# Interleaved partitions for the shifted field tiles, and 512-wide matmuls for the offset-16 part, in a compressed-interaction kernel

## What was changed

The shifted tiles and `x4` take the quarter q as the inner index of the partition: partition 4l + q. The repeated rows of `x4` are rotated by 4q instead, so tile t is one field further on for every t, a partition's tiles are adjacent in the scratch tensor, and each of the four loads writes every fourth partition. The scratch tensor gets half a copy more, stored by a third DMA. The offset-16 part takes its two operands from a tile `x16` of its own (64 rows x two column halves of 512, two DMAs of 256 KB) in place of eight DMAs of quarters; its product, rounding and rest are 512 wide instead of 256, and TensorE reads them in two 512-wide matmuls instead of eight 256-wide ones. The field offsets of the tables come with the ids in one load. In the head, `xs_hi` of chunk 0 is loaded ahead of chunk 1's tiles, and both `xq` after them. The weights are laid out to match.

```diff
@@ -38,28 +38,29 @@
 PAIRS = PAIRS0 + PAIRS1
 ODD = 0
 XQR = 4
-def build(nc, table, ids, first_row, dense_t, w0a, w0b, w16, w1, w2, bias_cin, b2, wt1a, wt1b, bt1,
+ROWS = 2 * F + F // 2
+def build(nc, table, ids, dense_t, w0a, w0b, w16, w1, w2, bias_cin, b2, wt1a, wt1b, bt1,
           wt2, bt2, wt3, ones_in, mask_in, signs_in, y_out):
-    scratch = nc.dram_tensor("x_fields", (NCH, 2 * F, C), F32).ap()
+    scratch = nc.dram_tensor("x_fields", (NCH, ROWS, C), F32).ap()
     with ExitStack() as ctx:
         def sb(name, shape, dt=F32):
@@ -74,8 +75,7 @@
-        ids_sb = sb("ids_sb", [P, NCH, NBQ], I32)
-        first_row_sb = sb("first_row_sb", [P, 1], I32)
+        ids_sb = sb("ids_sb", [P, NCH * NBQ + 1], I32)
         rows_sb = sb("rows_sb", [P, NCH, NBQ], I32)
         rows_now = sb("rows_now", [P, KC, NBQ], I32)
@@ -86,7 +86,7 @@
         xs_lo = sb("xs_lo", [P, 2, SLO, C])
         xs_hi = sb("xs_hi", [P, SLO, C])
         xq = sb("xq", [P, XQR, Q4])
-        xq16 = sb("xq16", [P, 2, Q4])
+        x16 = sb("x16", [P, 2, HC])
         hid = sb("hid", [P, 2, 2, C])
         prod = sb("prod", [P, RING, 2, C])
@@ -94,9 +94,9 @@
         part_hi = sb("part_hi", [P, SRING, 2, C], F32R)
         part_lo = sb("part_lo", [P, SRING, 2, C], F32R)
-        prod16 = sb("prod16", [P, Q4])
-        round16 = sb("round16", [P, Q4], F32R)
-        parts16 = sb("parts16", [P, Q4], F32R)
+        prod16 = sb("prod16", [P, HC])
+        round16 = sb("round16", [P, HC], F32R)
+        parts16 = sb("parts16", [P, HC], F32R)
         direct = sb("direct", [P, 2, C])
         h1 = sb("h1", [P, C])
         qprod = sb("qprod", [P, Q4])
@@ -117,9 +117,9 @@
         w16_round = sb("w16_round", [P, O], F32R)
         w16_rest = sb("w16_rest", [P, O])
-        w16_hi = sb("w16_hi", [P, G4, O], F32R)
-        w16_lo = sb("w16_lo", [P, G4, O], F32R)
-        signs = sb("signs", [P, 1 + 2 * G4])
+        w16_signed = sb("w16_signed", [P, 2, O])
+        w16_parts = sb("w16_parts", [P, 2, O], F32R)
+        signs = sb("signs", [P, 1 + 2 * 2 + 1])
         w1_sb = sb("w1_sb", [P, NS, O])
         w1_hi = sb("w1_hi", [P, NS, O], F32R)
         w1_lo = sb("w1_lo", [P, NS, O], F32R)
@@ -164,7 +164,7 @@
         s_store = [sem(f"x_stored{i}") for i in range(2)]
         s_lo = [sem(f"lo_loaded{i}") for i in range(2)]
         s_hi = sem("hi_loaded")
-        s_xq16 = [sem(f"xq16_loaded{i}") for i in range(2)]
+        s_x16 = sem("x16_loaded")
         s_xq = [sem(f"xq_loaded{i}") for i in range(XQR)]
         s_lo_pair0 = [sem(f"lo_pair0_loaded{i}") for i in range(2)]
@@ -293,7 +293,7 @@
                 wait_apart(pool, s_rows_now, g)
                 for k in range(KC):
-                    wait_apart(pool, s_store[k % 2], 32 * ((KC // 2) * (g - 1) + k // 2 + 1))
+                    wait_apart(pool, s_store[k % 2], 48 * ((KC // 2) * (g - 1) + k // 2 + 1))
                     gather(g, k, rows_now[:, k, :])
         @block.sync
@@ -301,40 +301,52 @@
             def shifted(c, at, tiles):
                 row = scratch[bass.ds(c, 1), at:at + 1, 0:1]
-                return bass.AP(row.tensor, row.offset, [[C, F], [G4 * C, tiles], [1, C]],
+                return bass.AP(row.tensor, row.offset, [[C, F], [C, tiles], [1, C]],
                                runtime_checks=row.runtime_checks)
+            def stored(c):
+                return scratch[bass.ds(c, 1), :, :].rearrange("a m n -> (a m) n")
             def store(g, k):
                 c = KC * g + k
                 wait_apart(sp, s_gather[k], 16 * NBQ * (g + 1))
+                for at, n in ((0, F), (F, F), (2 * F, ROWS - 2 * F)):
+                    sp.dma_start(stored(c)[at:at + n, :].rearrange("l (q n) -> (l q) n", n=Q4),
+                                 gathered[0:G4 * n, k, :, :].rearrange("p i d -> p (i d)")).then_inc(s_store[k % 2], 16)
+            def wait_stored(g, k):
+                wait_apart(sp, s_store[k % 2], 48 * ((KC // 2) * g + k // 2 + 1))
+            def load_x4(c, p):
+                for q in range(G4):
+                    at = (F - G4 * q) % F
+                    sp.dma_start(x4[q:P:G4, p, :], stored(c)[at:at + F, :]).then_inc(s_x4[p], 16)
+            def load_lo(c, p, lo, hi, loaded):
+                for q in range(G4):
+                    sp.dma_start(xs_lo[q:P:G4, p, lo:hi, :], shifted(c, lo, hi - lo)).then_inc(loaded, 16)
+            def load_x16(c):
                 for i in range(2):
-                    sp.dma_start(stored(c)[F * i:F * i + F, :].rearrange("l (q n) -> (l q) n", n=Q4),
-                                 gathered[:, k, :, :].rearrange("p i d -> p (i d)")).then_inc(s_store[k % 2], 16)
-            def wait_stored(g, k):
-                wait_apart(sp, s_store[k % 2], 32 * ((KC // 2) * g + k // 2 + 1))
-            def stored(c):
-                return scratch[bass.ds(c, 1), :, :].rearrange("a m n -> (a m) n")
-            def load_x4(c, p):
+                    at = F // 2 * i
+                    sp.dma_start(x16[:, i, :], stored(c)[at:at + 2 * F, :].rearrange("r (j n) -> (r j) n", n=HC)
+                                 ).then_inc(s_x16, 16)
+            def load_xq(c, k):
+                for j in range(4):
+                    sp.dma_start(xq[F * j:F * j + F, k, :],
+                                 stored(c)[0:F, Q4 * j:Q4 * j + Q4]).then_inc(s_xq[k], 16)
+            def load_hi(c):
                 for q in range(G4):
-                    sp.dma_start(x4[F * q:F * q + F, p, :], stored(c)[0:F, :]).then_inc(s_x4[p], 16)
-            def load_lo(c, p, lo, hi, loaded):
-                for q in range(G4):
-                    sp.dma_start(xs_lo[F * q:F * q + F, p, lo:hi, :],
-                                 shifted(c, G4 * lo + q, hi - lo)).then_inc(loaded, 16)
-            def load_xq(c, k, shift, to, loaded):
-                for j in range(4):
-                    sp.dma_start(to[F * j:F * j + F, k, :],
-                                 stored(c)[shift:shift + F, Q4 * j:Q4 * j + Q4]).then_inc(loaded[k], 16)
+                    sp.dma_start(xs_hi[q:P:G4, :, :], shifted(c, SLO, SLO)).then_inc(s_hi, 16)
             def spread(g, k):
@@ -346,37 +358,37 @@
                 load_x4(c, k % 2)
                 load_lo(c, k % 2, 0, SLO, s_lo[k % 2])
-                wait_apart(sp, s_p16, c - 1)
-                load_xq(c, k % 2, F // 2, xq16, s_xq16)
+                wait_apart(sp, s_p16, c)
+                load_x16(c)
                 if not isinstance(g, int):
                     wait_apart(sp, s_qp, c - 3)
-                load_xq(c, k, 0, xq, s_xq)
+                load_xq(c, k)
                 spread_hi(g, k - 1)
             def spread_hi(g, r):
-                c = KC * g + r
-                if not isinstance(g, int) or c > 0:
-                    wait_apart(sp, s_prod, pairs1(g, r - 1, PAIRS1))
-                for q in range(G4):
-                    sp.dma_start(xs_hi[F * q:F * q + F, :, :],
-                                 shifted(c, G4 * SLO + q, SLO)).then_inc(s_hi, 16)
+                wait_apart(sp, s_prod, pairs1(g, r - 1, PAIRS1))
+                load_hi(KC * g + r)
             sp.dma_start(ids_sb[:], ids).then_inc(s_ids, 16)
-            sp.dma_start(first_row_sb[:], first_row).then_inc(s_ids, 16)
             store(0, 0)
-            for c in range(2):
-                wait_stored(0, c)
-                load_x4(c, c)
-                load_lo(c, c, 0, 2, s_lo_pair0[c])
-                load_lo(c, c, 2, SLO, s_lo[c])
-                if c == 0:
-                    store(0, 1)
-                load_xq(c, c, F // 2, xq16, s_xq16)
-                load_xq(c, c, 0, xq, s_xq)
-            spread_hi(0, 0)
+            wait_stored(0, 0)
+            load_x4(0, 0)
+            load_lo(0, 0, 0, 2, s_lo_pair0[0])
+            load_lo(0, 0, 2, SLO, s_lo[0])
+            load_x16(0)
+            store(0, 1)
+            load_hi(0)
+            wait_stored(0, 1)
+            load_x4(1, 1)
+            load_lo(1, 1, 0, 2, s_lo_pair0[1])
+            load_lo(1, 1, 2, SLO, s_lo[1])
+            wait_apart(sp, s_p16, 1)
+            load_x16(1)
+            load_xq(0, 0)
+            load_xq(1, 1)
             for k in range(2, KC):
                 spread(0, k)
             with sp.Fori(1, NG) as g:
@@ -520,35 +532,32 @@
         @block.vector
         def _(dve):
-            dve.wait_ge(s_ids, 32)
-            dve.tensor_tensor(rows_sb[:].rearrange("p c i -> p (c i)"), ids_sb[:].rearrange("p c i -> p (c i)"),
-                              first_row_sb[:].broadcast_to([P, NCH * NBQ]), ALU.add).then_inc(s_rows, 1)
+            dve.wait_ge(s_ids, 16)
+            dve.tensor_tensor(rows_sb[:].rearrange("p c i -> p (c i)"), ids_sb[:, 0:NCH * NBQ],
+                              ids_sb[:, NCH * NBQ:].broadcast_to([P, NCH * NBQ]), ALU.add).then_inc(s_rows, 1)
             dve.wait_ge(s_w, 16 * NLOADS)
-            for at in ((slice(F, 2 * F), slice(0, 1)), (slice(2 * F, P), slice(0, 1)), (slice(0, P), slice(1, SLO))):
```

(83 more changed lines are left out.)

## The computation

```python
def _cin(x, Ws, bs):
    B, F, D = x.shape
    h = x
    directs = []
    n_layers = len(Ws)
    for i, (W, b) in enumerate(zip(Ws, bs)):
        O = W.shape[0]
        H = h.shape[1]
        z = jnp.einsum('bhd,bmd,ohm->bod', h, x, W.reshape(O, H, F))
        z = jax.nn.relu(z + b[None, :, None])
        if i < n_layers - 1:
            half = O // 2
            h, direct = (z[:, :half, :], z[:, half:, :])
        else:
            direct = z
        directs.append(direct)
    out = jnp.concatenate(directs, axis=1)
    return jnp.sum(out, axis=-1)

e = jnp.stack([tbl_0[ids[:, 0]], tbl_1[ids[:, 1]], ...], axis=1)
z = _cin(e, (W0, W1, W2), (b0, b1, b2))
h = jnp.concatenate([z, dense_ctx], axis=1)
h = jnp.maximum(h @ W_top1 + b_top1, 0.0)
h = jnp.maximum(h @ W_top2 + b_top2, 0.0)
y = h @ W_top3
```

## Where the time went without the edit

| | |
|---|---|
| time, median of 3 | 625.17 us (623.62 to 626.16) |
| span of the profiled execution | 621.6 us |
| TensorE matmul busy | 579.0 us (93%) |
| VectorE busy | 534.8 us (86%) |
| ScalarE busy | 295.0 us (47%) |
| GpSimd busy | 324.6 us (52%) |
| TensorE in the chain that ended last | 86% |
| moved by DMA | 88.93 MB, mean 143 GB/s |

### Profiler output for the unedited kernel

The page is one execution under the profiler, slowest core; times in us unless marked ns, Lnnn a source line. Parts: engine busy times, 40 slices in busy tenths (PEclk is TensorE's granted clock), DMA queues, the critical chain, the costliest instruction groups (busy, mean ns, idle before and its releaser), DMA issues.

```text
span 621.6 us, 6234 instructions
## 1 busy us (share of the span) xinstructions
PE 579.0 (93%) x1888; PEld 318.9 (51%) x1888; DVE 534.8 (86%) x317; ACT 295.0 (47%) x255; POOL 324.6 (52%) x135
## 2 busy tenths in 40 slices
PE   0068999999999999999999999999999999999998
PEld 0023555556555555555555555555555555555456
DVE  1327999999999999999999999999999999999920
ACT  0034637372644637472735546373727456365222
POOL 5773888894999989888787969600000000000000
PEclk9997999999999999999999999999999999999997
DMA  6879795939496885949494967859393958606000
GB/s 183 187 170 210 161 209 114 208 100 199 99 206 128 177 171 134 209 95 202 102 204 94 206 139 163 183 122 200 91 207 86 202 104 187 135 0 136 0 0 1
DMA packets 39102, 88.93 MB, mean 143 GB/s; under 512 B 9226, under 2 KB 19850, under 8 KB 39086
## 3 DMA queue, kind: packets, MB, share of 16 engines
q1 hardware_dynamic: 32816, 83.98, 63.5%
q0 software_dynamic: 4096, 2.11, 1.9%
q10 hardware_dynamic: 2174, 2.65, 1.4%
HBM read 84.51 MB, written 4.20 MB: 143 GB/s over the span
## 4 chain that ended last, share of the span: by engine, by line
PE 86%; DMA 3%; POOL 2%; DVE 2%; SPq 2%; ACT 2%; issue 1%; DVEq 0%
PE z_ps L693 49%; PE z_ps L702 29%; POOL gathered L280 2%; PE z_ps L729 2%; PE q_ps L741 1%; DMA xq<-x_fields 1%; DMA gathered<-in_table,rows_sb 1%; PE z0b_ps L752 1%; PE z_ps L802 1%; SPq L336 1%; DVE raw L611 1%; DVE prod L558 1%; ACT hid L422 1%; ACT part_hi L408 1%; SPq L330 1%
## 5 line engine op out<-in xcount | busy, mean ns | idle before, releaser
L693 PE MATMUL z_ps<-prod,w_sb 128*128 128x512 f32 x752 | 338.4, 596 | 31.3 <-DVE prod L558 31.3
L280 POOL DMA_INDIRECT gathered<-in_table,rows_now x96 | 274.8, 2863 | 41.9 <-issue 27.4
L693 PEld LDWEIGHTS z_ps<-prod,w_sb 128*128 128x128 f32 x752 | 142.0, 191 | 188.0 <-issue 182.2
L408 ACT ACTIVATE part_hi<-raw 128x1536 fp32r<-128x1536 f32 (+1 forms) x64 | 115.6, 1807 | 82.7 <-DVE raw L611 82.3
L634 DVE TENSOR_TENSOR part_lo<-raw,part_hi 128x1536 fp32r<-128x1536 f32 (+1 forms) x64 | 137.5, 2148 | 8.5 <-ACT part_hi L408 8.5
L422 ACT ACTIVATE hid<-z_ps,bias_sb 32x1024 f32<-32x1024 f32 (+1 forms) x90 | 99.6, 1107 | 56.5 <-PE z_ps L729 55.4
L702 PE MATMUL z_ps<-part_hi,w_hi 128*128 128x512 f32 x240 | 93.8, 466 | 0.0
L558 DVE TENSOR_TENSOR prod<-x,xs_lo 128x2048 f32<-128x2048 f32 x32 | 72.0, 2286 | 21.9 <-DMA xs_lo<-x_fields 21.9
L702 PE MATMUL z_ps<-part_hi,w_lo 128*128 128x512 f32 x240 | 76.9, 396 | 0.0
L702 PE MATMUL z_ps<-part_lo,w_hi 128*128 128x512 f32 x240 | 76.8, 396 | 0.0
L611 DVE TENSOR_TENSOR raw<-hid,xs_lo 128x2048 f32<-128x2048 f32 x32 | 73.0, 2280 | 0.0
(11 more groups left out here) (62 smaller groups left out, 232.4 us busy)
## 6 DMA issues: line engine op xcount, KB each, us to landing
xs_hi<-x_fields SPq DMA_DIRECT2D x64, 512.0 KB, 8.8
xs_lo<-x_fields SPq DMA_DIRECT2D x56, 512.0 KB, 8.6
x<-x_fields SPq DMA_DIRECT2D x64, 128.0 KB, 2.7
x_fields<-gathered SPq DMA_DIRECT2D x32, 128.0 KB, 10.3
xs_lo<-x_fields SPq DMA_DIRECT2D x16, 256.0 KB, 6.8
xq<-x_fields SPq DMA_DIRECT2D x128, 32.0 KB, 9.0
gathered<-in_table,rows_now POOLq DMA_INDIRECT x96, 7.7
w_sb<-in_w ACTq DMA_DIRECT2D x1, 512.0 KB
```

Of the source, the lines that this page charges most:

```text
L280: pool.indirect_dma_start(out=gathered[:, k, i, :], out_offset=None, in_=table, in_offset=bass.IndirectOffsetOnAxis(ap=rows[:, i:i + 1], a ...
L408: nc.scalar.activation(flat(part_hi, i % SRING, i), flat(raw, i % RAWS, i), ACT.Copy).then_inc(s_part_hi, 1)
L693: last = pe.matmul(out[:, half, :], weights[j], prod[:, at, j, HC * half:HC * half + HC], start=start and j == 0, stop=stop and j == 1)
```

## On the chip

The kernel needs nearly the same time, 0.28% less.

| | before | after |
|---|---|---|
| time, median | 624.82 us (20 runs, 622.61 to 626.65) | 622.74 us (20 runs, 622.13 to 625.38) |
| ratio | | 0.9972, 95% interval 0.996 to 0.9985 |
| span of the profiled execution | 621.6 us | 621.5 us |
| TensorE matmul busy | 579.0 us | 576.5 us |
| VectorE busy | 534.8 us | 542.3 us |

A forecast was written before the change was run, and what follows sets the result against it. TensorE was taken to bound the steady part, and chunk 1 the head. 625.2 us less 7.0 us in the stages and 1.5 us in the head gave 616.7 us, between 610.0 and 622.0.

The forecast's parts named there:

- The 7.0 us: Stages, TensorE's offset-16 part: 0.94 us of matmuls become 0.50 us, giving back 0.44 us in each of 16 chunks.
- TensorE stay the limit: Stages: TensorE sets the pace before and should still do so after, though VectorE is left little slack.
- VectorE's wait for ScalarE's rounding: Stages: about 1.0 us a chunk of waiting, from which TensorE's 0.44 us and VectorE's 0.53 us are taken.
- 0.53 us more on VectorE: Stages: two VectorE operations widen by 256 elements, about 0.27 us each, 0.53 us a chunk.
- its slowest case: Tile loads gain no rate, chunk 1 starts 4 us later, VectorE delays TensorE 0.9 us a chunk: 628.5 us; slower 0.06.
- a loss of 4 us: Head: 2 MB of high tiles ahead of chunk 1 at 225 GB/s lose near 4 us net.
- a gain of 4 us or more: Head: interleaved partitions bring tile loads to the weights' 297 GB/s, gaining about 4 us or more.
- a gain of 1.5 us: Head: value taken between the loss and the gain, weighing the gain somewhat higher.
- The high tiles of chunk 0 ahead of chunk 1: Head: 2 MB more ahead of chunk 1's offset-16 product, 9.3 us at 225 GB/s, some 4 us in the store pause.

## Afterwards

### Why the prediction was wrong

**The main cause.** The 7.0 us that two 512-wide matmuls in place of eight 256-wide ones were to save in the stages did not come, because the stages stopped being set by TensorE. They are set after the change by a closed loop of three engines: TensorE ends a stage, ScalarE makes two copies and rounds the offset-16 product, VectorE computes its rest (`parts16`) and goes on to the last product of the stage, and TensorE's last matmuls of the stage wait for that. The change widened two links of it, the rounding from 0.42 to 0.63 us and the rest from 0.49 to 0.75 us. TensorE waited for a product 17 times, where before the change it did so twice. A stage, taken as a fourteenth of the time from stage 0 to stage 14 in the profiled execution, went from 34.35 to 34.68 us. With two sums of VectorE that stood behind that rest moved ahead of it, into the wait, and nothing else altered, a stage took 33.84 us and the kernel 611.28 us, ratio 0.9779 (0.9753 to 0.9805) to before, against 0.9972 (0.996 to 0.9985) for the change as it was.

**The step that failed: reading a wait as slack.** The prediction had TensorE stay the limit and its saving of 7.0 us lie wholly on the path. For that it took VectorE's wait for ScalarE's rounding, 1.0 us a stage, as room in which 0.44 us less on TensorE and 0.53 us more on VectorE would fit, with under 0.1 us left over. But a wait for something that stands in the same loop as the waiting engine's later work is a link, not room. Only what lies ahead of the wait is absorbed by it: with the offset-16 product cut back to half its width (0.68 to 0.42 us) the wait grew from 0.82 to 1.10 us, the stage stayed at 34.69 us and the time at 623.07 us. What the wait itself is made of counts in full: with ScalarE's rounding cut back by 0.21 us the stage fell by 0.21 us, to 34.47 us, and the time to 620.53 us, although ScalarE is busy 48% of the span. What lies behind the wait counts too: moving the two sums, 1.45 us, from behind it to ahead of it shortened the stage by 0.84 us, down to where TensorE is the limit again. The wider rest lies behind the wait as well, but was not varied alone.

**How little room there was.** Of the 34.68 us of the stage after, 0.21 us are the wider rounding, as measured, and some 0.26 us the wider rest, by its durations. Without them the loop would take 34.21 us; the stage before was 34.35 us. So the real slack before was some 0.14 us a stage, an estimate from these durations, where the prediction saw 1.0 us. The prediction had this danger in its slowest case, through ScalarE's rounding, but gave it little weight. That case priced it at 0.9 us a chunk, and the 0.84 us above bear that size out. Its total does not come out, though: 625.2 us less the 7.0 us saved, plus 4 us in the head and 16 x 0.9 us, are 636.6 us, not 628.5 us.

**TensorE's own saving was sized rightly.** It was forecast that eight 256-wide matmuls, 0.94 us together, become two 512-wide ones, 0.50 us together; these took 0.46 us. With the sums moved ahead, where TensorE is the limit again, a stage is 0.51 us shorter than before the change, 7.1 us in 14 stages. The size of the term was right; that all of it would show in the time was wrong, because the path moved to the loop.

**The head: right mechanism, size missed.** The prediction weighed a loss of 4 us (tile loads at their old rate, 225 GB/s) against a gain of 4 us or more (297 GB/s, the rate of the weights) and took a gain of 1.5 us, a value between two cases and not the size of either. The loads came at 394 GB/s and the head was 5.5 us shorter. With the layout alone undone the loads ran at 221 GB/s, the head was 13.1 us longer than after the change and 7.6 us longer than before it, so the loss at the old rate was undersized too, and the kernel took 636.89 us, ratio 1.0198 (1.0169 to 1.0227) to before. With the interleaved partitions kept but the tiles read in 4 KB pieces (which then hold other fields than the weights are for) the rate was 384 GB/s and the kernel took 624.60 us. So the spread over the partitions makes the rate. The Trainium skill, in "SBUF — State Buffer", section "Door 1: The DMA port swizzle", says that a transfer's bandwidth depends on how many of the 16 SBUF ports its partitions reach, that 32 adjacent ones reach 8 and all 128 reach 16. By its map, every fourth partition of the 128 reaches all 16. The traces show the rates, 221 and 394 GB/s, and agree with that, though they don't show the ports themselves.

**The high tiles of chunk 0 ahead of chunk 1** do cost, as was forecast: with the old load order put back, at the new rate, the offset-16 product of chunk 1 started 1.7 us earlier in the trace. The kernel took 621.70 us, ratio 0.9946 (0.9926 to 0.9966), an interval that overlaps with that of the change.

**The sum.** In the profiled executions -5.5 us in the head, +4.6 us in 14 stages and +0.8 us in the tail leave -0.1 us; the timed medians differ by 2.1 us. The two profiled executions are one run each out of a spread of 3 to 4 us: that of after lay 0.8 us above its median, that of before, by its span, about 1.2 us below. The granted clock in their last 22 us was 0.80 of full speed after and 0.85 before, which goes with the 0.8 us of the tail.

### What to carry to other kernels

Before a wait is counted as slack, follow its releaser back: if it leads through another engine to the engine that sets the pace and from there to the work that stands behind the wait, the wait belongs to a loop, and only work ahead of it is free. Compare the sum of the loop's links with the period of the busy engine; the smaller the difference, the sooner a saving on the busy engine is worth nothing, and an exchange of order that fills the wait brings the saving back (here some 12 us, ratio 0.9972 to 0.9779). What the same exchange does without the saving was not run; before the change TensorE set the pace. When a DMA writes 32 of the 128 partitions, spread them over the partition range instead of taking adjacent ones, and look for the gain where the loads set the pace, here in the head alone.

### What the runs showed of the hardware

- The same bytes, loaded from DRAM 32 partitions at a time, came at 221 to 225 GB/s into adjacent partitions and at 384 to 394 GB/s into every fourth one; pieces of 4 KB or more made almost no difference.
- The issue of such a load cost more on SyncE's queue. Eight `xs_lo` loads in a row took 3.77 us with adjacent partitions (first fence, the kernel with the layout undone) and 5.05 us with every fourth one (second fence, after), also with 4 KB pieces (5.17 us). Whether the queue's issue limits the head was not tested.

```profile
20.23 3.77 SPq L330 DMA_DIRECT2D xs_lo<-x_fields  x8
```

```profile
21.04 5.05 SPq L331 DMA_DIRECT2D xs_lo<-x_fields  x8
```

- In the stages the faster loads were worth nothing: with the layout undone a stage took 34.74 us, against 34.68 us.
